# Keeping the mix's rows on chip in a graph-and-attention layer kernel

**Profiler page.** One profiled execution on the slowest core, in us unless ns is written; L12 is line 12 of the kernel. 1 busy time (PEld: TensorE's weight loads), 2 busy tenths in 40 slices (PEclk: granted clock), 3 DMA queues, 4 the chain that ended last, 5 costly groups with the idle time before them and its releaser, 6 DMA issues. The chain is left out here.

```text
span 4599.7 us, 41906 instructions
## 1 busy us (share of the span) xinstructions
PE 3464.6 (75%) x12135; PEld 2280.2 (50%) x12135; DVE 2453.1 (53%) x6293; ACT 978.2 (21%) x1988; POOL 3114.4 (68%) x3120
## 2 busy tenths in 40 slices
PE   6578888888888998555555576999999999600477
PEld 3365454555555555333343364666666666400255
DVE  8747777666666555665444462344334434321477
ACT  6662222222100000000000153222222222100232
POOL 4417777777776776777777466777777777777630
PEclk8889999999888997777866656999999999855789
DMA  7464444444454664333334896444444434322687
GB/s 218 132 149 139 128 133 133 127 133 131 126 155 137 180 173 130 105 104 102 102 101 97 130 296 180 113 121 113 131 123 115 114 115 116 99 63 56 137 211 190
DMA packets 250713, 615.88 MB, mean 134 GB/s; under 512 B 70844, under 2 KB 127459, under 8 KB 245108
## 3 DMA queue, kind: packets, MB, share of 16 engines
q0 software_dynamic: 134096, 314.40, 26.1%
q1 hardware_dynamic: 116387, 298.78, 22.7%
HBM read 456.67 MB, written 156.16 MB: 133 GB/s over the span
## 5 line engine op out<-in xcount | busy, mean ns | idle before, releaser
L1046 POOL DMA_INDIRECT g_rows<-table,gcn_srcT x1664 | 1666.8, 1002 | 574.8 <-issue 478.7
L1118 PE MATMUL g_ps<-g_rows,g_hot 128*125 128x256 f32 x3328 | 1044.2, 458 | 458.8 <-issue 296.0
L1945 POOL DMA_INDIRECT n_rows<-gtab,so_own x1122 | 1093.2, 974 | 341.9 <-issue 341.9
L1388 DVE TENSOR_TENSOR acc<-acc,g_ps 125x256 f32 x1664 | 697.9, 419 | 722.8 <-PE g_ps L1118 589.0
L1118 PEld LDWEIGHTS g_ps<-g_rows,g_hot 128*125 128x125 f32 x3328 | 694.2, 223 | 771.1 <-issue 478.7
L1885 PE MATMUL p_ph<-f_xfT,f_w 128*128 128x500 f32 x1344 | 576.5, 585 | 31.6 <-DMA f_xfT<-xfT_d 31.6
L1891 PE MATMUL p_py<-f_w,f_hh 128*125 128x256 f32 x2688 | 590.4, 379 | 0.0
L1891 PEld LDWEIGHTS p_py<-f_w,f_hh 128*125 128x125 f32 x2688 | 504.7, 188 | 101.0 <-issue 27.4
L2088 DVE TENSOR_TENSOR p_ob<-p_py,p_xb 125x512 f32<-125x512 f32 x168 | 115.6, 691 | 698.5 <-PE p_py L1891 698.0
L1885 PEld LDWEIGHTS p_ph<-f_xfT,f_w 128*128 128x128 f32 x1344 | 256.8, 191 | 315.5 <-issue 310.3
L2116 ACT ACTIVATE f_hh<-p_ph,f_b 128x500 f32<-128x500 f32 x336 | 221.2, 677 | 616.3 <-PE p_ph L1885 616.0
(11 more groups left out here) (344 smaller groups left out, 4182.8 us busy)
## 6 DMA issues: line engine op xcount, KB each, us to landing
o_d<-p_ob SPq DMA_DIRECT2D x21, 1920.0 KB
z_ob<-o_d SPq DMA_DIRECT2D x21, 1920.0 KB
g_rows<-table,gcn_srcT POOLq DMA_INDIRECT x1664, 2.8
n_rows<-gtab,so_own POOLq DMA_INDIRECT x1122
gout<-n_o SPq DMA_DIRECT2D x33, 408.0 KB, 2.5
xnT_d<-a_xnT SPq DMA_DIRECT2D x25, 500.0 KB, 2.9
m_area<-xnT_d SPq DMA_DIRECT2D x25, 500.0 KB, 3.7
qT_d<-m_area SPq DMA_DIRECT2D x25, 500.0 KB, 2.8
```

Of the source, the lines that this page charges most:

```text
L1046: pool.indirect_dma_start(out=rows[:, g % RING, j], out_offset=None, in_=K.table, in_offset=bass.IndirectOffsetOnAxis(ap=K.gcn_srcT[:, 4 * ...
L1118: mm = pe.matmul(ps[q, p % 4, b], hot[:, g % 4, 2 * j + b], rows[:, g % RING, 2 * j + b], start=True, stop=True, skip_group_check=True)
L1388: dve.tensor_tensor(a, a, ps[q, p % 4, b], ALU.add).then_inc(add_s, 1)
L1945: pool.indirect_dma_start(out=rows[:, c % 3, j], out_offset=None, in_=K.gtab, in_offset=bass.IndirectOffsetOnAxis(ap=K.gat_src[:, c * W + ...
```

**Starting point.**

| what | value |
|---|---|
| time, median of 3 | 4597.89 us |
| profiled execution, its own time | 4601.53 us |
| its span in the profile | 4599.7 us |
| PE / DVE / ACT / POOL busy | 75% / 53% / 21% / 68% of the span |
| mean granted TensorE clock | 0.857 |
| HBM read / written | 456.67 MB / 156.16 MB |

**Task.**

```python
xn = _layernorm(x)                      # x: 12500 nodes x 256, f32
x = x + gnn(xn, edge_index) + mix(xn)   # 200000 edges; mix: linear attention, 8 heads
x = x + ffn(_layernorm(x), edge_index2) # graph attention picks 2 of 4 experts per node

# end of gnn
deg  = segment_sum(ones, dst)           # self loops included
dinv = rsqrt(max(deg, 1))
norm = dinv[src] * dinv[dst]
out  = segment_sum(xw[src] * norm[:, None], dst) + b_gcn
# end of mix
out = qkv / normalizer[..., None]
return out.reshape(b, l, D_MODEL) @ wo + bo
```

**Change tried.** The root of the degree is kept (`K.root`). In the second pass the rows x + mix are no longer written to DRAM: they are multiplied by the root of the degree and added to `acc` at once, so that the later multiplication with `dinv` restores them. The two biases are no longer added by matmuls with a row of ones, but in the second norm, where `pre` stood in the scaling of `acc`.

```diff
 # degrees: deg -> K.root, kept after the stage
-dve.tensor_scalar(deg[q], pdeg[q, 1, 0:NT], 1.0, None, ALU.add)
+dve.tensor_scalar(K.root[q], pdeg[q, 1, 0:NT], 1.0, None, ALU.add)
 # gather_mix, sync engine
                     if k >= 2:
-                        sp.wait_ge(out_x[k % 2], 32 * (k // 2))
+                        sp.wait_ge(fold_s, (k - 1) * SUB)
                     rows_in_two(sp, xo[:, k % 2], A.x[...], in_x[k % 2])
-                    sp.wait_ge(x_s, (k + 1) * 2)
-                    rows_in_two(sp, K.pre_d[k], xo[:, k % 2], out_x[k % 2])
 # gather_mix, tensor engine
                         for j in (2 * a, 2 * a + 1):
                             for c in range(KC):
-                                pe.matmul(..., kvw[:, c], start=c == 0, stop=False, ...)
-                            mm = pe.matmul(..., K.ones[0:1, q], b_out[0:1, 0], start=False, stop=True, ...)
+                                mm = pe.matmul(..., kvw[:, c], start=c == 0, stop=c == KC - 1, ...)
                         mm.then_inc(o_s, 1)
 # gather_mix, vector engine
                 def add(p, tiles):
                     dve.wait_ge(mm_s, p + 1)
+                    if folded[0]:
+                        dve.wait_ge(fold_s, folded[0])
...
                         dve.tensor_tensor(two, two, (pb, pc)[a][q]..., ALU.add).then_inc(x_s, 1)
+                        dve.wait_ge(x_s, 2 * k + a + 1)
+                        dve.wait_ge(add_s, 2 * p + 2)
+                        for j in (2 * a, 2 * a + 1):
+                            t = k * SUB + j
+                            dve.scalar_tensor_tensor(K.acc[q, t], xo[q, s, j], K.root[q, t:t + 1], K.acc[q, t], ALU.mult, ALU.add
+                                                     ).then_inc(fold_s, 1)
+                        folded[0] += 2
 # second_norm
-                    rows_in_two(sp, pre[:, k % RING], K.pre_d[k], in_p[k % RING])
+                for n, a in enumerate((A.bo, A.b_gcn)):
+                    sp.dma_start(bias[:, n], a.rearrange("(a o) -> a o", a=1).to_broadcast([P, D])).then_inc(bias_s, 16)
...
-                    dve.wait_ge(in_p[r], 32 * (k // RING + 1))
-                        dve.scalar_tensor_tensor(x1[q, r, j], K.acc[q, t], K.dinv[q, t:t + 1], pre[q, r, j], ALU.mult, ALU.add
+                        dve.scalar_tensor_tensor(x1[q, r, j], K.acc[q, t], K.dinv[q, t:t + 1], bias[q, 0], ALU.mult, ALU.add
...
+                dve.wait_ge(bias_s, 32)
+                dve.tensor_tensor(bias[:, 0], bias[:, 0], bias[:, 1], ALU.add).then_inc(bias_s, 1)
+                dve.wait_ge(bias_s, 33)
                 statistics(0)
```

More of the change, by code:

```diff
@@ L326, in degrees_unsorted @@
         by_tile = m.sb("du_by_tile", [P, TN])
-        deg = m.sb("du_deg", [P, NT])
         psum = m.ps("du_psum", [P, TN])
@@ L351, in _ @@
                     dve.wait_ge(both_s, 1)
-                    dve.tensor_scalar(deg[q], pturn[q], 1.0, None, ALU.add).then_inc(deg_s, 1)
+                    dve.tensor_scalar(K.root[q], pturn[q], 1.0, None, ALU.add).then_inc(deg_s, 1)
                     dve.wait_ge(root_s, 1)
-                    dve.reciprocal(K.dinv[q], deg[q]).then_inc(deg_s, 1)
+                    dve.reciprocal(K.dinv[q], K.root[q]).then_inc(deg_s, 1)
                     dve.wait_ge(deg_s, 3)
@@ L360, in _ @@
                     act.wait_ge(deg_s, 2)
-                    act.activation(deg[q], deg[q], ACT.Sqrt).then_inc(root_s, 1)
+                    act.activation(K.root[q], K.root[q], ACT.Sqrt).then_inc(root_s, 1)
             @block.tensor
@@ L427, in first_half @@
         diff = m.sb("a_diff", [P, 2, TN])
-        deg = m.sb("a_deg", [P, NT])
         degree = m.sb("a_degree", [P, NT])
@@ L713, in _ @@
                 dve.wait_ge(both_s, 3)
-                dve.tensor_scalar(deg[q], pdeg[q, 1, 0:NT], 1.0, None, ALU.add).then_inc(deg_s, 1)
+                dve.tensor_scalar(K.root[q], pdeg[q, 1, 0:NT], 1.0, None, ALU.add).then_inc(deg_s, 1)
                 dve.tensor_copy(degree[q], pdeg[q, 1, 0:NT]).then_inc(deg_s, 1)
@@ L721, in _ @@
                 dve.wait_ge(root_s, NB + 1)
-                dve.reciprocal(K.dinv[q], deg[q]).then_inc(v, 1)
+                dve.reciprocal(K.dinv[q], K.root[q]).then_inc(v, 1)
                 dve.wait_ge(both_s, 4)
@@ L971, in gather_mix @@
         bk = part(8380, 256)
-        b_out = part(8636, 512, "p (a o) -> p a o", a=2)
         qT = part(2048, 2000, "p (s c n) -> p s c n", s=2, c=KC)
@@ L1002, in gather_mix @@
         above_s, head_s, met_s, chosen, kept_s = (m.sem("d_" + s) for s in ("above", "head", "met", "chosen", "kept"))
-        in_n, out_q, in_q, in_x, out_x = ([m.sem(f"m_{x}{s}") for s in range(2)] for x in (
-            "in_n", "out_q", "in_q", "in_x", "out_x"))
+        in_n, out_q, in_q, in_x = ([m.sem(f"m_{x}{s}") for s in range(2)] for x in ("in_n", "out_q", "in_q", "in_x"))
+        fold_s = m.sem("m_fold")
         SHORT, SPREAD = 2, 4
@@ L1058, in _ @@
                 sp.dma_start(bk[0:1], A.bk.rearrange("(a o) -> a o", a=1)).then_inc(w_s, 16)
-                for n, a in enumerate((A.bo, A.b_gcn)):
-                    sp.dma_start(b_out[0:1, n], a.rearrange("(a o) -> a o", a=1)).then_inc(w_s, 16)
                 for a in range(2):
@@ L1097, in _ @@
                                      ).then_inc(listed, 16)
-                    sp.wait_ge(x_s, (k + 1) * 2)
-                    rows_in_two(sp, K.pre_d[k], xo[:, k % 2], out_x[k % 2])
                     if k + 2 < NB:
                         load2(k + 2)
-                for s in range(2):
-                    sp.wait_ge(out_x[s], 32 * ((NB + 1 - s) // 2))
                 sp.wait_ge(back, SHORT)
@@ L1125, in project_q @@
                         if k == 0:
-                            pe.wait_ge(w_s, 16 * 9)
+                            pe.wait_ge(w_s, 16 * 7)
                         pe.wait_ge(in_n[k % 2], 16 * (k // 2 + 1))
@@ L1194, in second @@
                             for c in range(KC):
[L1195 to L1198, removed]
+                                mm = pe.matmul((pb, pc)[a][q, (j % 2) * D:(j % 2 + 1) * D], qs[:, c, j * TN:(j + 1) * TN],
+                                               kvw[:, c], start=c == 0, stop=c == KC - 1, skip_group_check=True)
                         mm.then_inc(o_s, 1)
@@ L1380, in tiles_of @@
                     return four
+                folded = [0]
                 def add(p, tiles):
                     dve.wait_ge(mm_s, p + 1)
+                    if folded[0]:
+                        dve.wait_ge(fold_s, folded[0])
                     for b in range(2):
@@ L1423, in middle, with second @@
                         dve.tensor_copy(kvw.rearrange("p c o -> p (c o)"), pa[:]).then_inc(mid_s, 1)
-                def second(k, r):
+                def second(p, k, r):
                     s = k % 2
@@ L1601, in _ @@
                 dve.memset(ve[:, :, :, P:P + 1], 1.0).then_inc(one_s, 1)
-                dve.wait_ge(w_s, 16 * 9)
+                dve.wait_ge(w_s, 16 * 7)
                 dve.tensor_scalar(bq[:, 1], bq[:, 0], -1.0, None, ALU.mult).then_inc(one_s, 1)
-                dve.tensor_tensor(b_out[0:1, 0], b_out[0:1, 0], b_out[0:1, 1], ALU.add).then_inc(one_s, 1)
                 dve.memset(K.gat_last[:], 0).then_inc(one_s, 1)
@@ L1623, in _ @@
                     if 0 <= k < NB:
-                        second(k, r)
+                        second(p, k, r)
                     if 0 <= p - HIST - 6 < NT:
@@ L1633, in _ @@
                 dve.wait_ge(met_s, NT)
-                dve.wait_ge(one_s, 4)
+                dve.wait_ge(one_s, 3)
                 dve.tensor_scalar(K.gat_last[q], before[q], -1.0, 0.0, ALU.add, ALU.max).then_inc(chosen, 1)
@@ L1646, in second_norm @@
         prod = m.sb("c_prod", [P, 2, KC, GW])
-        pre = m.sb("c_pre", [P, RING, SUB, D])
+        bias = m.sb("c_bias", [P, 2, D])
         x1 = m.sb("c_x1", [P, RING, SUB, D])
@@ L1667, in second_norm @@
         above_s, seen_v, seen_a, last_s = (m.sem("c_" + n) for n in ("above", "seen_v", "seen_a", "last"))
+        bias_s = m.sem("c_bias_s")
         got = [m.gather_sem(f"c_got{s}") for s in range(RING)]
-        in_p = [m.sem(f"c_in{s}") for s in range(RING)]
         out_1 = [m.sem(f"c_out_1{s}") for s in range(RING)]
@@ L1677, in _ @@
             def _(sp):
-                def load(k):
-                    if k >= RING:
-                        sp.wait_ge(x1_s, (k - RING + 1) * SUB)
-                    rows_in_two(sp, pre[:, k % RING], K.pre_d[k], in_p[k % RING])
+                for n, a in enumerate((A.bo, A.b_gcn)):
+                    sp.dma_start(bias[:, n], a.rearrange("(a o) -> a o", a=1).to_broadcast([P, D])).then_inc(bias_s, 16)
                 sp.dma_start(wg[:, :, 0:GW], A.W_gat.rearrange("(c p) o -> p c o", p=P)).then_inc(w_s, 16)
@@ L1685, in _ @@
                     sp.dma_start(att[:, n], a.rearrange("(o h) e -> o (h e)", o=1).to_broadcast([P, GW])).then_inc(w_s, 16)
-                for k in range(RING):
```

(5 more changed lines are left out.)

**Predicted.** The prediction took TensorE to bound the mix's second pass, GpSimd's gathers close behind, and DMA the second norm. Gains of 78 - 16 - 10 = 52 and 20 us gave 4598 - 72 = 4526 us, range 4492 to 4562.

**After the run.** Change in run time: -1.2%.

The changed kernel takes 4549.15 us (median of 4 runs, 4542.3 to 4557.03) against 4598.98 us for the kernel before on the same chip (4 runs, 4593.97 to 4611.01). The ratio is 0.9881 with a 95% interval of 0.9861 to 0.9901, that is 46 to 64 us less. Timed once more it took 4550.44 us, against 4609.55 us for the kernel before, a ratio of 0.9886 (0.9860 to 0.9913). The profiled execution took 4542.30 us, the fastest of the four, and its span is 4540.4 us, 59.3 us under the span of the kernel before.

A forecast was written before the change was run, and what follows sets the result against it.

The forecast's parts named there:

- TensorE sets the pace in the second pass, and GpSimd's gathers are close behind: Mix's second pass: TensorE busy 533 of 595 us; GpSimd waits 73 us for its sums.
- The bias matmuls are worth 78 us less some 10 in pauses, under a ceiling of 73: Second pass: removing them frees 78 us of TensorE, some 10 in pauses; GpSimd's 73 us of waits cap the gain.
- The folds bring back 16 us of their 48: Second pass: 100 folds add 48 us to VectorE, a third of which, about 16 us, returns as waits.
- The stores cost little: Second pass: the rows' stores go, but at a DMA share of 0.56 they cost little.
- In the second norm a quarter less traffic lets GpSimd set the pace, worth 20 of its 46 us of waits: Second norm: DMA is busy 0.92 of 197 us; with less traffic GpSimd, needing 150 us, sets the pace, saving about 20.
- Later stages shift unchanged: Stages after the second norm: they start earlier but keep their length, adding nothing to the 72 us gain.
- The way to the slower side: Folds delay one-hots and sums by 48 us and as much again, bias matmuls were hidden: about 4640 us; chance of slower 0.03.

**Why the forecast held in its direction and its range, and what was off in it.**

The forecast was 4526 us, between 4492 and 4562, as a sum of 52 us in the mix's second pass and 20 us in the second norm. It measured 4549.15 us, a ratio of 0.9881 (0.9861 to 0.9901). The main cause is the bias matmuls: the kernel before with those 200 matmuls left out, and nothing else changed, took 4549.37 us, and its second pass 530 us in place of 582, as in the changed kernel (531). Keeping the rows on chip, which the change is named for, shortened the second norm by about 10 us and the second pass by nothing net, and in the medians even that does not show beside the matmuls alone (4549.37 us against 4549.15 and 4550.44). With the bias matmuls left in place it did give something: the changed kernel with them put back took 4588.97 us against 4605.14 of the kernel before timed with it, 13 to 28 us less by the interval. The two parts together give less than their sum.

- *TensorE sets the pace in the second pass, and GpSimd's gathers are close behind.* Right. With the bias matmuls put back into the changed kernel the second pass took 573 us again, and GpSimd's wait for TensorE was 64 us (73 before, 11 in the changed kernel).
- *The bias matmuls are worth 78 us less some 10 in pauses, under a ceiling of 73.* The step that was mis-sized: it makes 68 us, and left out alone they gave 52. GpSimd's wait fell from 72.8 to 8.7 us, and its own pace took back 11: the time between issues rose from 110.7 to 117.9 us and the gathers from 400.9 to 404.8. A gather that waited does not show the 0.3 us that otherwise lie before it; that is a reading of the rows and was not tested, and by it a ceiling read from waits alone is too high. By the gathers' own pace the stage could hardly be shorter than 404.8 + 117.9 = 523 us, 59 us under before. The shortest second pass of any run, with the folds and the stores both left out, agrees: 521 us, with 4 us of waits for TensorE.
- *The folds bring back 16 us of their 48.* About right: with the folds left out of the changed kernel it took 4537.8 us, 11 to 13 us less, and the second pass 521 us against 531 to 542 in the runs that had them. The 42 us that VectorE spends on them there are thus mostly covered by its idle time.
- *The stores cost little.* Too low: they were put at nothing. Without folds on either side the second pass took 530 us with the stores and 521 without. With folds it took 547 and 549 us with the stores and 531 to 542 without, and the stores alone, put back into the changed kernel, raised its median by 7 to 9 us. What makes them cost this is not shown: the gathers take 411 us, as in the slowest profile without stores, and TensorE's one long wait for a load varies from 5 to 11 us without the stores as well. So the forecast's 52 us for the second pass, which was measured as 51, is partly luck: the matmuls gave 16 us less than their 68, the folds took about what was put down for them, and the stores, put at nothing, made up most of the difference.
- *In the second norm a quarter less traffic lets GpSimd set the pace, worth 20 of its 46 us of waits.* Half right, and the other step that was mis-sized. The stage shortened by 9.8 us (207.0 to 197.2), and with reads put back it took 203 to 209. DMA traffic had been a limit. But once it was not, GpSimd did not set the pace: it waited 36 us for ScalarE and VectorE to use pieces, because only three groups of pieces have a place. With six places the stage took 180 us and the kernel 4534.0. In the kernel before, five places shortened the stage by 4 us only, and VectorE waited 59 us for the rows there, though the kernel's median fell by 11 us. The stage's two limits, traffic and places, lay at nearly the same height, and the change took away one.
- *Later stages shift unchanged.* Right: graph attention and experts took 1461.9 and then 1462.5 us, and between 1461.6 and 1464.7 us in every kernel profiled.
- *The way to the slower side,* folds behind waits and hidden matmuls, would have needed the matmuls to be off the path. They were on it. Its 4640 us also does not follow from its own terms: 48 us and as much again, with no gain, make 4598 + 96 = 4694.

Of the 23 us between the forecast and the median, 10 are the second norm's. The profiled pair is 59 us apart and the medians 50: the profiled execution was the fastest of its four, 7 us under their median. The profile of the repeat, 5 us longer, had its excess in the second pass and in the rest of the gather stage (536 and 787 us against 531 and 783), where the same code differs by 10 us from run to run.

What stays open: why the stores cost what they do, and what it would bring to let the sync engine load two more blocks before it waits for the sort, which was not tried. Nor was it told apart whether the second norm's start (6.8 us from its first VectorE instruction to the first scaled row before, 4.0 after) came from the short bias load or from an idle queue.

**What to carry to other kernels.**

Look for the smallest part of an edit that lies on the engine that sets the pace, and run it alone: here leaving out 200 matmuls of one row each saved 47 to 74 us alone. Not moving 25 MB saved 13 to 28 us alone, and nothing that showed once the matmuls were gone. A bound from waits has to be checked against the follower's own pace. And when a transfer is taken out of a stage, count the buffers of what follows it in line, because the room that the transfer's own buffers leave free may be what makes its removal pay: this kernel's second norm shortened by 10 us with the old buffers (207.0 to 197.2), and by 30 with two more for the pieces and two more for x1 (177.4).

**What the runs showed of the hardware that was not expected.**

A matmul with one row of ones costs TensorE as much as one with 128 rows: 484 and 464 ns for 1x256 beside 453 and 440 ns for 128x256 in the same stretch. The Trainium skill (TensorE: Matmul & The Clock Gate, "Step-by-step: what each phase is for") says that throughput is a matter of the columns streamed, one per cycle; the height of the contraction does not come into it. The rows agree that the height does not count. They do not show one column per cycle: 453 ns for 256 columns is 1.8 ns a column, about four cycles at 2.4 GHz, and no run here varied the type to say why.

A wait in one engine's order holds the loads behind it. In the changed kernel with stores and reads put back, the sync engine issued a store at 1471.77 us and a load of q at 1472.60. The next in its order, a load of rows into the stored buffer, came at 1479.02, once the store had left it, and another load of q only behind that, at 1480.56; without stores these followed within 2 us. The Trainium skill (DMA: Bandwidth & Descriptors, "Anatomy of one DMA — SWDGE (gpsimd) path") states that a semaphore wait happens on the issuing sequencer and never in the DMA engines. These issues agree: what stood behind the waiting load was not issued until it was. TensorE shows no wait for any of the loads that were held.

The second pass differed by 11 us between profiled kernels with the same code in it: 531 and 535 us at a granted clock of 0.86, 536 at 0.85, 538 and 542 at 0.84. Differences of under 10 us in that stage, from one profile each, say little.
